# Walking a mixture-of-experts block schedule on TensorE with a hardware loop of eight blocks in place of straight code

## The chip, the cores and the metric

One core of a Trainium2 chip runs the whole program. The metric is the device time of one execution in microseconds (us); lower is better.

## The reference

A layer norm and cross attention over 154 context rows, then a second layer norm and a mixture of eight experts, of which each of the 2 x 1024 rows takes its best two:

```python
x = x + _L0_xattn_ref(_layernorm(x), ctx_1024, ...)        # 16 heads, ALiBi
x = x + _L0_ffn_ref(_layernorm(x), Wg, bg, W1, b1, W2, b2)
...
gate_scores = softmax(x @ Wg + bg); topk_scores, topk_idx = top_k(gate_scores, 2)
for e in range(8):                                          # 256 -> 1024 -> 256
    h = gelu(x @ W1[e] + b1[e]);  y = h @ W2[e] + b2[e]
    output = output + y * combine_w[..., e:e + 1]
```

## The kernel before, in words

The program is written by hand, with one instruction stream per engine and semaphores between them. It has two stages.

**Stage one** (to about 215 us) does the attention and the gate in tiles of 128 rows. Each row is written twice into `xlist`, a list per expert in device memory. VectorE then works out a schedule: 39 blocks (`NBLK`) of 128 rows, each of one expert. For block t, `sched_i[0, 1, t]` holds its expert. Only the running program knows these numbers.

**Stage two** walks the 39 blocks; the change touches only this stage. In step t

- SyncE loads the rows of a block from `xlist` (queue line L524),
- TensorE transposes the rows of block t + 2 (`turn_rows`, four matmuls, line L1320), and in eight rounds f does the first product of block t + 1 (`up`, six matmuls of 128 columns) and the second product of block t (`down`, one matmul of 512 columns and one of 256); all of these carry line L1084,
- ScalarE copies the transposed rows (L777) and takes the gelu (L785), four tiles of 128 columns per half block,
- VectorE splits the result into two half-precision parts (L1040, L1042) and weighs the product of the last block (L1059 to L1066),
- GpSimd adds the weighed rows to the output with an indirect DMA (L630).

The weights of all experts lie in SBUF. `up` and `down` address them with a register: `experts` (L336) loads the expert numbers of the coming steps from `sched_i` into registers with one TENSOR_LOAD, and before most matmuls an address is worked out by one FUSED_REGOPS (shown as ISA in the program's order). Such instructions, the waits that stand alone (EVENT_SEMAPHORE), and register arithmetic (ALU_OP, shown as REGISTER_ALU) are run by the engine's sequencer, which also hands the matmuls on.

Two helpers walk the blocks. `blocks` writes an entry of steps, a hardware loop `Fori` whose body has `size` steps, and a last group of four; it is used by ScalarE, VectorE, SyncE and GpSimd with a body of four, and loads expert numbers in each group. In its body the step number is a register, so what a wait compares with is worked out by register arithmetic. `straight` writes every step out, with a load of expert numbers for each 22 steps; only TensorE uses it. A step of TensorE waits for `xt_in` and `xT_done` (rows here, rows copied), `h_done` (the bank of `up` is free), `yb_d` (the bank of `down` is free) and `hh_lo` (VectorE has split a half).

Of the kernel before, what the change touches and what calls it, by code (L numbers as in the profile page):

```python
# [19 lines left out]
NBLK = (2 * B * NQ - E) // P + E  # L20
# [131 lines left out]
def program(nc, x, w1, w2, bias2, pack_a, wq, pack_v, pack_o, b_qk, c32_in, c16_in, kink_in, ids_in, q_rows, k_row, out):  # L152
# [12 lines left out]
    with ExitStack() as ctx:  # L165
# [167 lines left out]
        def experts(eng, t, n):  # L333
            first = max(t, 0) if isinstance(t, int) else t
            n = min(t + n, NBLK) - first if isinstance(t, int) else n
            _, values = nc.values_load_multi_w_load_instructions(sched_i[0:1, 1, ds(first, n)], engines=[eng.engine],  # L336
                                                                 min_val=0, max_val=E - 1,
                                                                 skip_runtime_bounds_check_because="the schedule holds no more than E - 1")
            return [None] * (first - t if isinstance(t, int) else 0) + list(values)

        def blocks(step, eng, first, ahead=None, size=4):
            def group(t, n, slot):
                known = None if ahead is None else experts(eng, t, n + ahead)
                for k in range(n):
                    step(t + k, (slot + k) % 4, *([] if ahead is None else [known[k:]]))

            group(first, 3 - first, first % 4)
            with eng.Fori(3, NBLK - 3 - size, size) as t:
                group(t, size, 3)
            group(NBLK - 4, 4, 3)  # L350

        def straight(step, eng, first, ahead=None, most=NBLK):

            t = first
            while t < NBLK:
                n = min(most, NBLK - t)
                known = None if ahead is None else experts(eng, t, n + ahead)
                for k in range(n):
                    step(t + k, (t + k) % 4, *([] if ahead is None else [known[k:]]))
                t += n  # L360

        def pad_lists(eng, which):
            eng.wait_ge(s.n_done, 1)
            eng.wait_ge(s.padid, 1)
            _, lengths = nc.values_load_multi_w_load_instructions(cnt_i[0:1, 0, which[0]:which[-1] + 1], engines=[eng.engine],
                                                                  min_val=0, max_val=B * NQ,
                                                                  skip_runtime_bounds_check_because="a list's length")
            for e, length in zip(which, lengths):
                eng.dma_start(xlist[ds(length + e * LIST, P), :], pad_rows[:].bitcast(i32)).then_inc(s.pads, 16)
# [4 lines left out]
        def _(sp):  # L374
# [144 lines left out]
            def load_block(t, slot):  # L519
                _, (r,) = nc.values_load_multi_w_load_instructions(sched_i[0:1, 0, ds(t, 1)], engines=[sp.engine], min_val=0, max_val=XROWS - P,  # L520
                                                                   skip_runtime_bounds_check_because="a block of a list or of the spare rows")
                wait_alone(sp, s.xT_ps_d, t - 3)
                wait_alone(sp, s.ex_d, t - 3)
                sp.dma_start(block_rows[slot].bitcast(i32), xlist[ds(r, P), :]).then_inc(S[f"xt_in{slot}"], 16)  # L524
# [557 lines left out]
        def _(pe):  # L1082
# [266 lines left out]
            def step(t, slot, e):  # L1349
# [8 lines left out]
                for f in range(FC):  # L1358
                    if ahead:
                        up(t + 1, f, w1e, 1 - slot % 2)  # L1360
                    if here:
                        down(t, f, w2e, slot % 2)

            straight(step, pe, -2, 1, 22)


_NAMES = ["x", "w1", "w2", "b2", "pack_a", "wq", "pack_v", "pack_o", "b_qk"]
# [16 lines left out]
```

## Time and profile before

| | us |
|---|---|
| median of three runs | 463.74 |
| lowest and highest | 463.05, 464.29 |
| the profiled execution, its own time | 463.05 |
| its span, first to last instruction | 461.0 |
| stage two on TensorE, from its first transposes to its last product | 224 to 450 |

The mean granted clock of TensorE is 0.962 of 2.4 GHz in that execution. Line numbers are those of the kernel before. PE is TensorE's matmul, PEld its weight load, DVE VectorE, ACT ScalarE, POOL GpSimd, SP SyncE; a q behind a name (PEldq, ACTq) is the engine's sequencer. In lines of the chain and of the timeline the first number is the start in us from the span's start, the second the duration. "Idle" names how long an engine stood before an instruction and what ended that; "issue" means that nothing in the profile ended it, so the engine had no instruction in hand.

### The profile page before, as it was taken

Reading aid. Unit: us, or ns where it says so; the run is one execution under the profiler, and the core shown is the slowest. Engines: PE = TensorE matmul, PEld = TensorE weight load, DVE = VectorE, ACT = ScalarE, POOL = GpSimd, SP = SyncE. Lnnn points to the kernel's source line nnn. Section 1 sums busy time; section 2 is a strip of 40 time slices with the busy share of each in tenths; the row PEclk is TensorE's granted clock in tenths of the full one; section 3 lists DMA queues with packets and bytes.
Section 4 is the critical chain, followed back from the end, with each engine's and each line's share of the span. In section 5 each row is a group of like instructions: output and inputs, shape, how many; then the busy total and the mean of one; then the engine's idle time right before and its main releaser. Section 6 shows DMA issues by size and latency. Waiting matters only on the chain.

```text
span 461.0 us, 16023 instructions
## 1 busy us (share of the span) xinstructions
PE 404.9 (88%) x5037; PEld 317.0 (69%) x5037; DVE 313.9 (68%) x849; ACT 241.4 (52%) x625; POOL 196.7 (43%) x337
## 2 busy tenths in 40 slices
PE   5879898899999999961599999999989999999980
PEld 3656666666677777841477777788767877777760
DVE  6577899999988776655166666666665666666661
ACT  2438677777777555742245454444444444444530
POOL 3201488888887645777012222222222222222331
PEclk9989999999999999995699999999999999999996
DMA  7568587777777633443323222222222232222210
GB/s 265 114 176 264 166 279 205 231 213 198 204 215 210 195 94 117 141 139 110 86 37 49 45 48 47 48 49 40 47 43 43 41 55 40 48 48 33 25 14 0
DMA packets 53993, 50.98 MB, mean 111 GB/s; under 512 B 24352, under 2 KB 47904, under 8 KB 53792
## 3 DMA queue, kind: packets, MB, share of 16 engines
q1 hardware_dynamic: 46152, 41.06, 31.6%
q0 software_dynamic: 7152, 8.47, 10.8%
q8 instruction: 46, 0.75, 0.7%
q10 hardware_dynamic: 624, 0.54, 0.4%
q14 instruction: 19, 0.16, 0.1%
HBM read 33.73 MB, written 17.50 MB: 111 GB/s over the span
## 4 chain that ended last, share of the span: by engine, by line
PE 47%; DMA 1%; issue 1%; DVE 1%; POOL 1%; SPq 0%; ACT 0%; ACTq 0%; DVEq 0%; POOLq 0%
PE ps L1084 45%; PE ps L1320 2%; DMA xlist<-rows,pos 1%; DMA area<-xlist 0%; POOL out L630 0%; DVE area L1042 0%; POOL xlist L599 0%; ACT area L785 0%; DVE area L1040 0%; SPq L520 0%; SPq L524 0%; DVE o L1062 0%; DVE o L1059 0%; DVE xn L1059 0%; DVE xn L1062 0%
## 5 line engine op out<-in xcount | busy, mean ns | idle before, releaser
L1084 PE MATMUL ps<-area,wts 128*128 128x128 f16 (+1 forms) x2896 | 193.7, 240 | 0.0
L1084 PEld LDWEIGHTS ps<-area,wts 128*128 (+1 forms) x2896 | 155.3, 102 | 39.1 <-issue 0.7
L1084 PE MATMUL ps<-wts,area 128*128 x624 | 151.9, 327 | 1.7 <-DVE area L1042 1.7
L785 ACT ACTIVATE area<-ps,late 128x128 f32<-128x128 f32 x312 | 88.9, 368 | 104.9 <-PE ps L1084 104.9
L1040 DVE TENSOR_SCALAR area<-area 128x512 f16<-128x512 f32 x78 | 33.1, 424 | 64.2 <-ACT area L785 64.1
L630 POOL DMA_INDIRECT out<-o,row_id x20 | 31.4, 1572 | 97.0 <-issue 67.3
L1084 PE MATMUL ps<-area 128*128 128x128 f16 (+3 forms) x832 | 67.1, 235 | 4.3 <-DMA area<-qd 2.1
L630 POOL DMA_INDIRECT out<-xn,row_id x19 | 30.1, 1586 | 76.6 <-issue 65.2
L1084 PEld LDWEIGHTS ps<-area 128*128 128x128 f16 (+1 forms) x832 | 51.6, 103 | 14.4 <-issue 5.1
L656 ACT ACTIVATE area<-ps 128x512 f32<-128x512 f32 x80 | 47.3, 594 | 23.8 <-PE ps L1084 22.0
L882 DVE TENSOR_REDUCE mx<-ps 128x3 f32<-128x462 f32 (+1 forms) x96 | 53.3, 577 | 7.3 <-PE ps L1084 7.0
L1042 DVE SCALAR_TENSOR_TENSOR area<-area 128x512 f16<-128x512 f32 x78 | 54.0, 692 | 2.7
L1084 PEld LDWEIGHTS ps<-wts,area 128*128 128x128 f16 x624 | 43.1, 97 | 7.0 <-issue 2.4
L867 DVE SCALAR_TENSOR_TENSOR wts<-stage,wts 128x1024 f16<-128x1024 f32 x32 | 38.7, 1209 | 2.4 <-ACT wts L650 2.4
L599 POOL DMA_INDIRECT xlist<-rows,pos x32 | 33.2, 1037 | 13.1 <-issue 9.0
L1084 PE MATMUL ps<-wts 128*128 128x128 f32 (+3 forms) x176 | 31.1, 329 | 6.0 <-DMA wts<-in_pack_a 4.7
L650 ACT ACTIVATE wts<-stage 128x1024 f16<-128x1024 f32 x32 | 33.3, 1044 | 0.0
L1084 PEld LDWEIGHTS ps<-wts 128*128 128x128 f32 (+1 forms) x176 | 26.1, 212 | 10.4 <-DMA wts<-in_pack_a 4.7
L777 ACT COPY area<-ps 128x512 f16<-128x512 f16 x39 | 23.3, 597 | 14.4 <-PE ps L1320 7.3
L547 POOL TENSOR_SCALAR rs<-mv 128x1 f32<-128x1 f32 x16 | 12.5, 782 | 41.3 <-DVE mv L805 38.6
L1320 PE MATMUL ps<-c,area 128*128 128x128 f16 x156 | 15.5, 223 | 11.8 <-DMA area<-xlist 10.3
L1320 PEld LDWEIGHTS ps<-c,area 128*128 128x128 f16 x156 | 11.9, 99 | 17.0 <-DMA area<-xlist 10.6
(123 smaller groups left out, 430.3 us busy)
## 6 DMA issues: line engine op xcount, KB each, us to landing
stage<-in_w SPq DMA_DIRECT2D x32, 512.0 KB, 4.2
area<-xlist SPq DMA_DIRECT2D x39, 130.0 KB, 2.1
area<-qd SPq DMA_DIRECT2D x16, 256.0 KB, 3.5
qd<-wts SPq DMA_DIRECT2D x48, 64.0 KB, 3.1
area<-in_x SPq DMA_DIRECT2D x16, 128.0 KB, 4.7
out<-area SPq DMA_DIRECT2D x16, 128.0 KB
xlist<-pad_rows SPq DMA_DIRECT2D x11, 130.0 KB, 2.8
area<-in_b SPq DMA_DIRECT2D x1, 1024.0 KB, 6.3
```

Source lines behind the costliest of these rows:

```text
L599: pool.indirect_dma_start(out=xlist, out_offset=bass.IndirectOffsetOnAxis(ap=pos[:, q, c:c + 1], axis=0), in_=rows[:, q, :].bitcast(i32), ...
L630: pool.indirect_dma_start(out=out_rows, out_offset=bass.IndirectOffsetOnAxis(ap=row_id[:, slot:slot + 1], axis=0), in_=ysb[slot % 2][:], i ...
L650: nc.scalar.activation(unit_place(u, 0), staged(u), ACT.Copy, scale=SW).then_inc(s.w_hi, 1)
L656: nc.scalar.activation(dst, ps[:, 3 + (NS * t + k) % 2, :], ACT.Exp, scale=1.0 / S_SCORE).then_inc(s.p_done, 1)
L777: nc.scalar.copy(xT[par], xT_ps[par]).then_inc(s.xT_done, 1)
L785: last = nc.scalar.activation(h32[par][:, c * P:(c + 1) * P], h_ps[par][m][:, f * P:(f + 1) * P], ACT.Gelu_apprx_tanh, bias=b1T[:, ds(e * ...
L867: dve.scalar_tensor_tensor(out=unit_place(u, 1), in0=staged(u), scalar=SW, in1=unit_place(u, 0), op0=ALU.mult, op1=ALU.subtract).then_inc( ...
L882: dve.tensor_reduce(mx[:, first:first + n], ps[:, (NG * t + g) % 3, 0:n * KW].rearrange("p (h k) -> p h k", h=n)[:, :, 0:NK], AX.X, ALU.ma ...
L1040: dve.tensor_scalar(hh_[par][:, 0, cols], h32[par][:, cols], S_H, None, ALU.mult).then_inc(s.hh_hi, 1)
L1042: dve.scalar_tensor_tensor(out=hh_[par][:, 1, cols], in0=h32[par][:, cols], scalar=S_H, in1=hh_[par][:, 0, cols], op0=ALU.mult, op1=ALU.su ...
L1084: return nc.tensor.matmul(out_, lhsT, rhs, start=start, stop=stop, skip_group_check=skip)
L1320: last = nc.tensor.transpose(xT_ps[slot % 2][:, n * P:(n + 1) * P], xt[slot][:, n * P:(n + 1) * P], ident16)
```

## The change

TensorE's 41 steps (t = -2 to 38) are walked by `blocks` with a body of eight, and `straight` goes.

```diff
-        def straight(step, eng, first, ahead=None, most=NBLK):
-
-            t = first
-            while t < NBLK:
-                n = min(most, NBLK - t)
-                known = None if ahead is None else experts(eng, t, n + ahead)
-                for k in range(n):
-                    step(t + k, (t + k) % 4, *([] if ahead is None else [known[k:]]))
-                t += n
...
-            straight(step, pe, -2, 1, 22)
+            blocks(step, pe, -2, 1, 8)
```

The steps are now an entry (t = -2 to 2), a loop that runs four times over eight steps (t = 3 to 34) and a last group (t = 35 to 38). Expert numbers were loaded twice: 21 values ahead of t = -2 and 19 ahead of t = 20. They are now loaded six times: 4 values ahead of t = -2, 9 ahead of each of t = 3, 11, 19 and 27, and 4 ahead of t = 35. No other engine's instructions are changed in number or order.

On TensorE, this is how a step of the walk begins before, here the step t = 20 with the load of expert numbers ahead of it; every other step has the same rows without the first. (`c` and `area` are the identity matrix and the rows; `wts` the weights. A matmul that is shown with two waits, or an ISA with two, has a wait of its own ahead of it, which the order doesn't list.)

```order
L336 TENSOR_LOAD sched_i
L1320 MATMUL ps<-c,area 128x128 [waits xT_done,xt_in2]
L1320 MATMUL ps<-c,area 128x128 x3
L1084 ISA [waits h_done,xT_done]
L1084 MATMUL ps<-area,wts 128x128 x2
...
L1084 MATMUL ps<-area,wts 128x128
L1084 ISA [waits hh_lo,yb_d]
L1084 MATMUL ps<-wts,area 128x512
L1084 MATMUL ps<-wts,area 128x256
```

On TensorE, this is how the loop's body begins now, with its first step (the lines are ten lower, since ten lines of the file are gone):

```order
L348 UNCONDITIONAL_BRANCH
L348 ISA
L336 TENSOR_LOAD sched_i
L1307 ISA
L1310 MATMUL ps<-c,area 128x128 [waits xT_done,xt_in1]
L1310 MATMUL ps<-c,area 128x128 x3
L1316 REGISTER_ALU
L295 REGISTER_ALU [waits xT_done]
L1074 ISA [waits h_done]
...
L295 ISA
L1330 REGISTER_ALU [waits yb_d]
L1074 ISA [waits hh_lo]
```

The load has moved into the body, and three pieces of register arithmetic stand where two waits of their own stood. And this is the end of the body, where TensorE jumps back or goes on to the last group:

```order
L1074 MATMUL ps<-wts,area 128x512
L1074 MATMUL ps<-wts,area 128x256
L348 REGISTER_ALU
L348 COMPARE_AND_BRANCH
L336 TENSOR_LOAD sched_i
L1310 MATMUL ps<-c,area 128x128 [waits xT_done,xt_in1]
L1310 MATMUL ps<-c,area 128x128 x3
L1074 ISA [waits h_done,xT_done]
```

A counter and a jump have come in, and the last group begins with its own load. The body of eight steps has 544 matmuls, each with its weight load, 325 ISA, 31 register operations, 8 waits of their own, one load and one jump: 1,454 instructions for the sequencer.

## Rows read from the trace of the kernel before

**Rows 1.** The page: busy time of each engine, and slices of 11.5 us
```profile
PE 404.9 (88%) x5037; PEld 317.0 (69%) x5037; DVE 313.9 (68%) x849; ACT 241.4 (52%) x625; POOL 196.7 (43%) x337
...
PE   5879898899999999961599999999989999999980
...
PEclk9989999999999999995699999999999999999996
```

**Rows 2.** The waits of PE from 229 to 437 us: in total, times, longest
```profile
PE ps L1320 <- issue: 1.5, 1, 1.5
PE ps L1084 <- DVE area L1042: 0.4, 1, 0.4
```

**Rows 3.** The chain that ended last, pieces from 300 to 353 us
```profile
303.53 5.38 PE ps L1084 x64
308.91 0.22 PE ps L1320 x4
309.13 5.41 PE ps L1084 x64
...
314.76 5.34 PE ps L1084 x64
...
337.27 5.38 PE ps L1084 x64
342.65 1.46 issue
344.11 0.38 PE ps L1320 x4
...
350.46 2.60 PE ps L1084 x31
```

**Rows 4.** Timeline of PE in a step without a load, from 263.6 us
```profile
264.01 0.50 PE L1084 MATMUL ps<-area,wts 128*128 128x128 f16 x6
264.44 0.50 PE L1084 MATMUL ps<-wts,area 128*128 x2
264.77 0.50 PE L1084 MATMUL ps<-area,wts 128*128 128x128 f16 x6
265.11 0.38 PE L1084 MATMUL ps<-wts,area 128*128 x1
```

**Rows 5.** Line L336 on the sequencers: count, then min/median/max ns, first and last start
```profile
L336 ACTq TENSOR_LOAD <-sched_i x10: 870/1116/1127, 218.5 to 429.4; - x10
...
L336 PEldq TENSOR_LOAD <-sched_i x2: 1857/2120/2382, 218.5 to 342.1; - x2
```

**Rows 6.** The same line from 425 to 432 us: the loads of ScalarE's and VectorE's last groups
```profile
L336 ACTq TENSOR_LOAD <-sched_i x1: 923/923/923, 429.4 to 429.4; - x1
```

**Rows 7.** ScalarE's timeline at a jump back, and (last row) at its last group
```profile
271.34 0.58 ACT L777 COPY area<-ps 128x512 f16<-128x512 f16 x1 [0.84 <-issue]
...
430.38 0.58 ACT L777 COPY area<-ps 128x512 f16<-128x512 f16 x1 [0.36 <-issue]
```

**Rows 8.** PE's sequencer from 246 to 428 us, 32 steps: lines L1084, L295, L1340
```profile
L1084 PEldq FUSED_REGOPS  x1280: 46/46/65, 246.0 to 427.9; - x183
...
L295 PEldq EVENT_SEMAPHORE  x64: 51/51/51, 246.5 to 423.0; - x64
...
L1340 PEldq EVENT_SEMAPHORE  x32: 51/51/51, 247.3 to 423.6; - x32
```

**Rows 9.** ScalarE's register arithmetic in its loop, line L781, same stretch
```profile
L781 ACTq ALU_OP  x64: 35/35/38, 249.0 to 426.6; - x64
```

**Rows 10.** Who waited for PE's line L1084 from 246 to 428 us (us, times)
```profile
  ACT area L785: 85.2, 64
```

**Rows 11.** The page: the queue of PE's instructions (packets, MB, share); a DMA issue
```profile
q8 instruction: 46, 0.75, 0.7%
...
area<-xlist SPq DMA_DIRECT2D x39, 130.0 KB, 2.1
```

## The prediction, written before the changed kernel ran

> **What bounds the kernel now.** I read the page first. TensorE is busy 404.9 of 461.0 us and its slices stand at 9 from the twentieth on, at full clock [rows 1]. The waits then say who holds it up in the walk over the blocks: from 229 to 437 us it stood once for 1.5 us with nothing in hand, and once for 0.4 us for VectorE, at the start [rows 2]. The other engines wait for TensorE: ScalarE 85.2 us in 64 waits, 1.3 us each time [rows 10]. So in this stage TensorE's own stream is the path. A microsecond that its sequencer adds reaches the end, unless matmuls already handed on cover it. The chain gives the rhythm: 303.53 to 314.76 us is two steps, 11.23 us, or 5.62 us each. From 337.27 to 350.46 us, two steps with the load of 19 expert numbers between them, it is 13.19 us [rows 3].
>
> **The loads of expert numbers.** The load at t = 20 lasts 1.857 us (the shorter of TensorE's two) [rows 5]. It cost 13.19 - 11.23 = 1.96 us. The gap itself is only 1.46 us [rows 3], so 0.40 us of the load lay under matmuls in hand; 0.50 us more went behind the gap, while the sequencer had no lead. A reload thus costs its duration plus 0.10 us. The load of 21 values ahead of t = -2 starts at 218.5 us and lasts 2.382 us [rows 5]. It ends at 220.9, and stage two's first transposes, which wait for their rows, come at 224. Making it 4 values gives nothing.
>
> The loop has four loads of 9 values, which no row shows. ScalarE's loads of 5 values last 1.116 us (the median of its ten) [rows 5], its last one with 4 values 0.923 us [rows 6], and TensorE's with 19 values 1.857 us. A line from 5 to 19 values gives 1.33 us for 9. ScalarE's step of 0.193 us for one value more would give 1.89 us, which the 19-value row caps at 1.86. The bounds are 1.12 and 1.86; I take 1.6, midway between the two readings, because the 9-value lists start at odd places as ScalarE's do, while the 19-value list starts at an even one. On registers there is a rule in the Trainium skill, page "Runtime: NRT & Kernel Launch", section "Instruction fetch mechanics": a TENSOR_LOAD costs about 200 ns a register even in bulk. The rows show 223 ns a value for 5 and 98 ns a value for 19, so it fits the small load and not the large one. By it 9 values would be an estimated 1.8 us, and my sum 0.8 us more.
>
> **The jump.** On ScalarE, with the same `blocks` helper, the engine stands 0.84 us at a jump back and 0.36 us at the last group, where nothing jumps [rows 7]. Of the 0.48 us between them 0.19 us is the longer load (1.116 less 0.923). That leaves 0.29 us for the jump, the counter and the address of the load. TensorE's entry into the loop has the address too and an unconditional jump. I take 0.3 us for each of the four passes; bounds 0.2 and 0.4.
>
> Four passes at 1.6 + 0.1 + 0.3 = 2.0 us make 8.0 us. The last group's load of 4 values costs 0.92 + 0.10 = 1.0 us. The load at t = 20 goes, and with it 1.96 us. **Sum of this part: +7.1 us**, with bounds 4 x (1.12 + 0.1 + 0.2) + 1.0 - 1.96 = +4.7 and 4 x (1.86 + 0.1 + 0.4) + 1.0 - 1.96 = +8.5 us.
>
> **Register arithmetic in each step.** Before, the sequencer runs (1280 + 64 + 32) / 32 = 43 instructions of its own a step [rows 8]. In the body it is 40 address operations, one wait and 30 / 8 = 3.75 arithmetic operations, and a few at the first step: about 45. An arithmetic operation is 35 ns on ScalarE [rows 9]; a wait on TensorE's sequencer is 51 ns and an address operation 46 ns [rows 8]. Is there cover? In the timeline of a step, the first six matmuls of `up` take 0.43 us until `down` starts (264.01 to 264.44), the next six 0.34 us (264.77 to 265.11) [rows 4]. The 0.09 us sits where two waits of their own stand ahead of and behind the six. So at the start of each step the sequencer is already the slower one, and one more operation costs about 0.045 us there. In that place three operations take the place of two waits (two of two at every fourth step): +0.045 us. The fourth stands ahead of `hh_lo` in the middle of a step, where matmuls follow each other without a gap; half of it hidden, that is +0.02 us. 32 steps x 0.065 = **+2.1 us**. The lower bound is 0, if arithmetic is as much cheaper than a wait as it is more numerous; the upper one is 5.62 / 43 = 0.13 us for each of two added operations if the sequencer sets the pace everywhere, 8.4 us. I take the near row's price, since most rounds show no gap, and hold more than about 5 us for unlikely.
>
> **What hides and what doesn't.** `straight` and `blocks` hand over the same matmuls with the same waits; banks, slots and lists are unchanged. The waits that now sit on register operations hold up TensorE's sequencer, and behind them stand only TensorE's own matmuls; the semaphores are ready long before, as TensorE waits for none of them [rows 2]. ScalarE's and VectorE's own loads at every fourth step stay covered, as TensorE, which they feed, comes later and not sooner. The stop of 2 us is a small share of the 45 us between two of them, so I leave the clock at full.
>
> **The sum.** The profiled execution took 463.05 us for a span of 461.0. 463.05 + 7.1 + 2.1 = 472.3 us; this execution is the fastest of the three, 0.69 us under their median of 463.74. Against the median it is **472.9 us**, 2.0% slower. The part's bounds give 463.74 + 4.7 = 468.4 and 463.74 + 8.5 + 5 = 477.2 us.
>
> **Rival one: code has to be fetched again at each jump back.** TensorE's instructions come by a queue of their own: 46 packets for 0.75 MB [rows 11], so 16 KB or 256 instructions each. The page counts 5037 matmuls and as many weight loads [rows 1], and 46 x 256 = 11,776 fits these with the sequencer's own. The body of 1,454 instructions is 5.7 packets, and a jump back goes over all of them. If the first is gone by then, TensorE stands for a fetch: a packet takes 0.7% of 16 x 461 us / 46 = 1.12 us, and with what a DMA needs from issue to landing (2.1 us for rows of `xlist` [rows 11]) I price it at 2.1 us. Three jumps back make +6.3 us: 472.9 + 6.3 = **479.2 us**. For it: the packets cover about the whole program once, so the code is not all held from the start. Against it: the four other engines jump back too, and ScalarE's stop there is explained by its load; but its body is far shorter. The Trainium skill, same page and section, says that a taken branch to a place outside the current two-page window forces such a fetch, but also that TensorE's store is larger than the other engines', 2048 instructions. Whether a body is kept while the code runs past it no row here shows; I rate the kept body higher, as 5.7 packets are few.
>
> **Rival two: not slower.** The body has two waits fewer in each step. If the 0.09 us at the start of a step [rows 4] is due to those waits alone and arithmetic of 35 ns hides, 32 x 0.09 = 2.9 us come back. If a load also costs TensorE 98 ns a value, 9 values take 0.88 us, of which 0.40 is covered: five such stops of 0.5 us are 2.5 us against the 1.96 us that go. The sum is -2.4 us, **461.3 us**. It decides if one arithmetic operation takes under half of a wait and a load of 9 is cheaper than ScalarE's of 5. The 1.116 us row speaks against the second half, and the jump would have to be free too.
>
> **Rival three: the sequencer sets the pace in the whole step.** Each of two more operations costs up to 0.13 us: +8.4 in place of +2.1 us, **479.2 us**. Against it: 0.34 us for six matmuls in the later rounds is their rate at full clock, without gaps.
>
> **How the numbers follow.** The forecast has 0.66, the fetch 0.17, the sequencer everywhere 0.07, a loop that costs less than the lower bound but still over 0.3% 0.04, within 0.3% 0.03, and faster 0.03. About 0.3% is what a measurement of this kernel can tell from no change. The range goes from the lower bound of the forecast to just above the two dearer rivals: 468.5 to 480 us.
>
> **What the profile of the changed kernel would show.** Five gaps marked "issue" ahead of the transposes, near t = 3, 11, 19, 27 and 35, about 45 us apart: 1.5 us or so at the passes and 0.5 us at the last group. Under the first rival the gaps at t = 11, 19 and 27 are about 2 us longer than the one at t = 3, and the instruction queue has as many packets as before. Without it the packets fall from 46 to some 26. TensorE's loads of 9 values should last 1.6 us. Steps inside the body should take 5.65 to 5.7 us in place of 5.62. I am wrong if 9 values load in about a microsecond, if steps inside the body keep 5.62 us, or if a gap appears that a load doesn't explain.

## The result and the profile after

| | before | with the loop of eight |
|---|---|---|
| median of four runs, us | 464.01 | 478.84 |
| lowest and highest, us | 463.05, 464.99 | 474.83, 480.38 |
| span of the profiled execution, us | 461.0 | 476.4 |
| mean granted clock of TensorE | 0.962 | 0.949 |

The changed kernel takes 1.031 times as long (95% interval 1.024 to 1.038). The page, in the lines that answer to [rows 1] and [rows 11] (slices are 11.9 us now, and lines of the file are ten lower than before):

```profile
PE   5878898999999999931989999899989997999980
...
PEclk9989899999999999975898999899989998999996
...
q8 instruction: 29, 0.48, 0.4%
```

TensorE's slices dip four times in the walk, at its stops, and the clock dips with them; before, the clock was flat there and the slices dipped once. The instruction queue has fallen from 46 packets to 29. The waits of PE from 225 to 460 us, against [rows 2]:

```profile
PE ps L1310 <- issue: 10.2, 5, 2.4
PE ps L1310 <- DMA area<-xlist: 0.4, 1, 0.4
PE ps L1074 <- DVE area L1032: 0.3, 1, 0.3
```

Five stops of 10.2 us in place of one of 1.5. The chain that ended last, around the stops ahead of t = 3 and t = 19 (start, us, what), against [rows 3]:

```profile
242.39 5.41 PE ps L1074 x64
247.80 2.17 issue
250.45 6.92 PE ps L1074 x64
257.59 5.28 PE ps L1074 x64
...
346.22 2.38 issue
348.98 7.16 PE ps L1074 x64
356.36 5.28 PE ps L1074 x64
361.86 5.28 PE ps L1074 x64
```

Two things are new. The 64 matmuls behind a stop take about 7 us in place of 5.4. After them they take 5.28, which before only the 64 at 236.10 us did, in the walk's first steps. Stretches of the changed kernel, with the granted clock in the third place from the end:

```profile
249.90:252.80 2.90, 2.83 (x20) 1.90 (x21) 0.37 (x1) 0.59 (x1) 1.71 (x1) 0.54 0.20 17
252.80:257.00 4.20, 4.20 (x49) 3.48 (x48) 1.15 (x3) 1.14 (x4) 0.00 (x0) 0.91 0.13 19
...
397.00:400.40 3.40, 3.15 (x23) 2.42 (x24) 0.34 (x1) 0.59 (x1) 1.55 (x1) 0.52 0.14 14
400.40:404.00 3.60, 3.60 (x47) 2.92 (x45) 1.16 (x3) 1.14 (x4) 0.00 (x0) 1.00 0.00 0
```

Behind each of the four stops of over 2 us TensorE works at about half clock, 1.2 GHz, for some 3 us and then at 2.4 GHz again. The sequencer's loads and jumps (count, min/median/max ns):

```profile
L336 PEldq TENSOR_LOAD <-sched_i x6: 912/2170/2188, 219.7 to 442.8; - x6
...
L348 PEldq COMPARE_BRANCH  x4: 83/218/242, 296.8 to 442.6; - x4
```

A load of 9 values lasts 2.17 to 2.19 us, and a jump back 0.22 to 0.24 us.

**Where the 15.4 us of span went.** I take a step as the time from the start of its first transposes to the next step's, read from the timeline. (The chain counts an overlap to what ran before, so its transposes start up to 0.2 us later.) Before, a step of the walk is 5.63 us.

| part of the walk | each, us | against before, us |
|---|---|---|
| five steps that end in a stop | 7.96, 8.47, 8.15, 8.16, 6.63 | +11.2, less 1.6 of the one stop of before: +9.6 |
| five steps behind a stop | 7.24, 7.67, 7.38, 6.95, 5.92 | +7.0, less 0.3: +6.7 |
| the other six of pass one | 5.50, 5.50, 5.68 to 5.80 | +0.2 |
| the other six of passes two to four | 5.50, the last 5.60 | -2.0 |
| all ahead of t = 2 | | +0.8 |
| the rest | | +0.1 |

The +0.8 us lies ahead of any edited step and is of the size by which equal kernels differ.

### The profile page after: what moved, and what is told of

Read it like the earlier page. It is cut to its first block, busy times and chain, and to the rows that moved or that the text cites. A ratio compares the mean times of both kernels' runs of the same rounds, so it can differ in the third digit from the quotient of the medians.

```text
span 476.4 us, 16113 instructions
## 1 busy us (share of the span) xinstructions
PE 411.7 (86%) x5037; PEld 321.7 (68%) x5038; DVE 314.1 (66%) x849; ACT 241.7 (51%) x625; POOL 196.7 (41%) x337
## 3 DMA queue, kind: packets, MB, share of 16 engines
q0 software_dynamic: 7152, 8.47, 10.5%
## 4 chain that ended last, share of the span: by engine, by line
PE 44%; issue 3%; DMA 3%; DVE 2%; POOL 1%; SPq 0%; ACT 0%; POOLq 0%; DVEq 0%; ACTq 0%
PE ps L1074 43%; PE ps L1310 2%; DMA out<-o,row_id 1%; DMA out<-xn,row_id 1%; DMA xlist<-rows,pos 1%; DMA area<-xlist 0%; POOL out L620 0%; DVE area L1032 0%; DVE xn L1049 0%; POOL xlist L589 0%; ACT area L775 0%; DVE o L1052 0%; DVE area L1030 0%; DVE xn L1052 0%; DVE o L1049 0%
## 5 line engine op out<-in xcount | busy, mean ns | idle before, releaser
L1074 PE MATMUL ps<-area,wts 128*128 128x128 f16 (+1 forms) x2896 | 197.6, 243 | 0.0
L1074 PEld LDWEIGHTS ps<-area,wts 128*128 (+1 forms) x2896 | 158.5, 103 | 41.2 <-issue 2.9
L1074 PE MATMUL ps<-wts,area 128*128 x624 | 154.8, 332 | 1.9 <-DVE area L1032 1.6
L1074 PEld LDWEIGHTS ps<-wts,area 128*128 128x128 f16 x624 | 46.9, 99 | 6.0 <-issue 3.2
L1074 PE MATMUL ps<-wts 128*128 128x128 f32 (+3 forms) x176 | 32.5, 340 | 6.0 <-DMA wts<-in_pack_a 4.7
L1310 PE MATMUL ps<-c,area 128*128 128x128 f16 x156 | 15.8, 226 | 20.2 <-issue 10.2
L537 POOL TENSOR_SCALAR rs<-mv 128x1 f32<-128x1 f32 x16 | 11.9, 742 | 41.2 <-DVE mv L795 38.2
```

Source lines behind the costliest of these rows:

```text
L1074: return nc.tensor.matmul(out_, lhsT, rhs, start=start, stop=stop, skip_group_check=skip)
L1310: last = nc.tensor.transpose(xT_ps[slot % 2][:, n * P:(n + 1) * P], xt[slot][:, n * P:(n + 1) * P], ident16)
```

## The experiments

In these texts "the stop" is the gap that a load makes in TensorE's work, marked "issue". Each kernel was timed beside the kernel before on its own chip; ratios are against that. The kernel before has a median of 463.0 to 465.1 us on these chips, so times of different experiments compare by their ratios.

**Written out, the same loads.**

```diff
-            blocks(step, pe, -2, 1, 8)
+            at_t = -2
+            for n in (5, 8, 8, 8, 8, 4):
+                known = experts(pe, at_t, n + 1)
+                for k in range(n):
+                    step(at_t + k, (at_t + k) % 4, known[k:])
+                at_t += n
```

> TensorE's steps stand in the same groups (5, 8, 8, 8, 8, 4) with the same loads of 9 expert numbers at t = 3, 11, 19, 27, but all written out: no loop, no register arithmetic, no jump. Theory A (the loads make the stop and the stop costs half the clock for some microseconds after it; a body that has run once is walked 0.12 us a step faster): the stops and the clock stay, the 0.12 us on 24 steps and three jumps of 0.3 us go: 478.8 + 2.9 - 0.9 = 480.8 us, and every step without a stop takes 5.6 us. Theory B (the loop, its arithmetic and jumps cost the time): falls to 463.7 + 4 x 2.3 + 1.0 - 2.0 = 472 us or less.

472.94 us, ratio 1.021 (1.016 to 1.025). The loads last the same 2.17 us, but the stops are 1.75 to 1.86 us, and only one of four costs clock. Its chain around that one:

```profile
294.78 1.86 issue
296.64 0.38 PE ps L1310 x4
297.03 7.14 PE ps L1074 x64
304.17 0.22 PE ps L1310 x4
304.39 5.28 PE ps L1074 x64
```

The steps behind the other three take 5.89 to 5.99 us. The time is theory B's within the noise (472 us), but both theories are half right. The loads alone, with no loop, are nearly 10 of the 15 us. The loop puts the rest on top: longer stops, by about 0.5 us, and three more stops that lose the clock. And this shows that the steps of 5.50 us are not due to the loop: they come here in straight code, right behind the half-clock step, and otherwise only at the start of the walk. Theory A's "kept body is faster" is thus no explanation of the 5.50.

**Body of sixteen.**

```diff
-            blocks(step, pe, -2, 1, 8)
+            blocks(step, pe, -2, 1, 16)
```

> The loop's body has sixteen steps, about 2,900 instructions (11 packets of 256), and two passes with loads of 17 values. If a body is kept only up to some size below this: the instruction queue has about 46 packets again, steps of the second pass take 5.6 us, and a jump back (one) may cost a fetch of 1 to 2 us. If it is kept: about 35 packets and 5.5 us a step in the second pass. Time: 463.7 + 2 x 2.2 + 1.0 - 2.0 = 467.2 us if the clock holds at stops of 1.8 us, 471 us if each costs 1.9 us of lost clock too.

484.82 us, ratio 1.046 (1.042 to 1.050). Here is the fetch that rival one described:

```profile
q8 instruction: 48, 0.79, 0.7%
```

```profile
L348 PEldq COMPARE_BRANCH  x2: 83/1878/3672, 345.8 to 447.5; - x2
```

The one jump back takes 3.67 us in place of 0.22, and with its load the stop is 7.9 us. The packets are 48: the second pass fetched its code again. Loads of 17 values last 4.1 and 4.2 us, 0.24 us a value as with 9, where my sum had 2.2 us for a whole pass. The time misses both of my sums (467.2 and 471 us) by far. Steps take 5.7 to 5.9 us in both passes, apart from the few of 5.50 right behind half clock.

**Body of four.**

```diff
-            blocks(step, pe, -2, 1, 8)
+            blocks(step, pe, -2, 1, 4)
```

> The body has four steps, eight passes with loads of 5 values, 1.12 us on ScalarE. Theory A: stops of 1.1 to 1.4 us, shorter than the 1.46 us of the kernel before that left the clock at full, so no clock is lost: 463.7 + 8 x 1.5 + 1.0 - 2.0 - 28 x 0.12 = 471.3 us, below the loop of eight although it has twice the stops. If any stop costs the clock: 8 x 1.9 us more, 486 us. Theory B: twice the jumps and loads, above the loop of eight.

481.37 us, ratio 1.036 (1.029 to 1.044). Theory A's 471.3 us does not hold. Theory B, slower than the loop of eight, stays open, as the two intervals overlap. Loads of 5 values last 1.23 us and the stops are 1.2 to 1.5 us. Two of the eight stops lost the clock (steps of 7.67 and 7.63 us behind them), though the one stop of 1.46 us before did not. The main miss is in theory A's sum: I had left out the 0.4 us that a step behind a stop takes longer even at full clock (6.0 us), and counted on steps of 5.50 us where they take 5.60. There are 27 packets: the body is kept.

**TensorE kept at work during the load.**

```diff
-            blocks(step, pe, -2, 1, 8)
+            def walked(t, n, slot, filled):
+                if filled:
+                    for _ in range(FILL):
+                        mm(ps[:, 7, 384:512], ident, ident, True, True, True)
+                known = experts(pe, t, n + 1)
+                for k in range(n):
+                    step(t + k, (slot + k) % 4, known[k:])
+
+            FILL = 8
+            walked(-2, 5, 2, False)
+            with pe.Fori(3, NBLK - 11, 8) as t:
+                walked(t, 8, 3, True)
+            walked(NBLK - 4, 4, 3, False)
```

> The loop of eight with eight single-precision matmuls of 128 columns into an unused part of a PSUM bank ahead of each load of 9 values, so that TensorE works for about 1.7 to 2.2 us while its sequencer loads; their result is not used. Theory A: the clock stays at full behind the loads and the 1.9 us a stop go, 478.8 - 7.6 = 471 us, while the load lasts 2.2 us as before. If the lost clock is no part of it: 479 us or, with the added matmuls not covered, up to 487 us.

475.81 us, ratio 1.027 (1.022 to 1.031). The largest gap is 0.8 us, the loads last 2.17 us as before, and the clock no longer falls:

```profile
PEclk9998999999999999975899999999999999999997
```

The four steps behind the stops take 6.00 to 6.09 us in place of 6.95 to 7.67. So the clock cost the changed kernel 29.2 - 24.2 = 5.0 us in these steps. The median is only 3 us lower, and the two intervals overlap, so the gain shows in the steps and not in the time alone. No step of 5.50 is left behind the stops; the steps take 5.73 to 5.84 us in pass one and 5.60 in the later ones. So what follows half clock gives part of its cost back: two steps at 0.27 us and fifteen at 0.10 us, an estimated 2 of the 5.0 us, which leaves the 3 us.

**No addresses to work out.** TensorE takes block t as of expert t mod 8.

```diff
-            straight(step, pe, -2, 1, 22)
+            for t in range(-2, NBLK):
+                step(t, t % 4, [t % E, (t + 1) % E])
```

> Straight code as before, but TensorE takes block t as one of expert t mod 8, so it loads no expert numbers and works out no addresses (40 FUSED_REGOPS a step fall away). What is left out is that the products use the scheduled expert's weights. Theory C (TensorE's sequencer sets the pace of 5.62 us a step, the matmuls alone need 5.50): every step takes 5.50 us and the load's 2.0 us go: 463.0 - 2.0 - 39 x 0.12 = 456.3 us. Theory D (5.50 us steps come from somewhere else, such as another engine's lateness): steps stay at 5.62 us and the time is 461.0 us.

457.39 us, ratio 0.985 (0.979 to 0.991). Every step from t = 1 on takes 5.50 us. Its chain:

```profile
303.66 0.22 PE ps L1320 x4
303.88 5.28 PE ps L1084 x64
309.16 0.22 PE ps L1320 x4
309.38 5.28 PE ps L1084 x64
```

This is theory C: 5.50 us is the matmuls' own time, and the 5.62 of before is the sequencer's. Nor are matmuls that are addressed with a register slower in themselves: behind half clock the changed kernel's steps, with all their addresses, take 5.50 us too. It also settles that the output DMAs and the other engines, which the chain of the changed kernel names in some steps of pass one, can keep up with 5.50 us.

**Sixteen values from an even place.** Each pass loads from t - 3, which is a multiple of eight, and uses nine of the values, from the fourth on. VectorE sets place 39 of the list to zero, since the last pass reads it too.

```diff
-            blocks(step, pe, -2, 1, 8)
+            def walked(t, n, slot, known):
+                for k in range(n):
+                    step(t + k, (slot + k) % 4, known[k:])
+
+            walked(-2, 5, 2, experts(pe, -2, 6))
+            with pe.Fori(3, NBLK - 11, 8) as t:
+                walked(t, 8, 3, experts(pe, t - 3, 16)[3:])
+            walked(NBLK - 4, 4, 3, experts(pe, NBLK - 4, 5))
```

> The loop of eight, each pass loading 16 values from t - 3 on, so from a place that is a multiple of eight, in place of 9 from t on. If a load costs 0.24 us a value whatever its place, it lasts 3.9 us, the stop 4 us, and the time is 478.8 + 4 x 1.7 = 485.6 us. If an even start makes it cheap, as with 19 values in 1.86 us before, it lasts 1.6 us or less, and the time is at most 478.8 - 4 x 0.6 - some lost clock = 470 to 476 us.

472.01 us, ratio 1.016 (1.010 to 1.022). The load of 16 values is half as long as that of 9:

```profile
L336 PEldq TENSOR_LOAD <-sched_i x6: 906/1108/1124, 219.9 to 435.8; - x6
```

The stops are 1.15 to 1.4 us, and none lost the clock. This one change takes back almost half of what the change cost. Without half-clock steps the pace is plain to see: 5.72 to 5.80 us a step in pass one, 5.60 in passes two to four, 29 packets.

**One value a step, in the loop and in straight code.** The straight version is shown; in the loop a pass starts with two values, and each later step loads one more in the same way.

```diff
-            straight(step, pe, -2, 1, 22)
+            known = [None, None]
+            for t in range(-2, NBLK):
+                step(t, t % 4, known)
+                known = [known[1]] + (experts(pe, t + 2, 1) if t + 2 < NBLK else [None])
```

> The loop of eight, but a pass starts with a load of 2 values and each later step loads one value (SyncE's loads of one last 0.28 us). TensorE has about 0.4 us of work in hand at a step's end, so no stop over 0.5 us is left and the clock stays at full. Theory C: the sequencer has no slack, so each load of one value costs its 0.28 us and its address more: 5.6 + 0.35 = 5.95 us a step, 463 - 2 + 39 x 0.33 + 4 x 0.8 = 477 us. Theory D: the loads are hidden, steps 5.5 to 5.6 us, 463 us or below.

> Straight code as before, with a load of one value in each step in place of loads of 21 and 19. Theory C: 5.62 + 0.28 = 5.9 us a step, 463 - 2 + 39 x 0.28 = 472 us. Theory D: the load is covered by matmuls in hand, 461 us.

483.28 us (ratio 1.042, 1.036 to 1.048) and 475.95 us (1.025, 1.019 to 1.032). Both miss theory D. The loop is slower than theory C's sum too; in straight code that sum, 472 us or 1.9% over the kernel before, lies just inside the interval. In straight code a load lasts 0.30 us and a step 6.0 us, 0.38 more than before; in the loop steps take 6.0 to 6.3 us. As I read it, the 0.4 us of work in hand at a step's end covers nothing here, because a sequencer that sets the pace has no time to win it back before the next load.

**A cheaper reload in straight code.** 24 values ahead of t = -2; ahead of t = 23, 15 or 16 values from place 24 on. The version with 15 is shown; the other also sets place 39 to zero.

```diff
-            straight(step, pe, -2, 1, 22)
+            known = experts(pe, -2, 26)
+            for t in range(-2, 23):
+                step(t, t % 4, known[t + 2:])
+            late_ = known[25:]
+            tail = experts(pe, 24, 15)
+            step(23, 3, [late_[0], tail[0]])
+            for t in range(24, NBLK):
+                step(t, t % 4, tail[t - 24:])
```

> Straight code with 24 expert numbers loaded ahead of t = -2 (hidden while TensorE waits for its rows) and 16 values from place 24 on ahead of t = 24, in place of 19 from place 20. If 16 values from an even place cost 1.11 us and each further one 0.25 us (16 + 3 = 1.86 us, 16 + 5 = 2.38 us before), this load lasts 1.11 us and the stop costs 1.2 in place of 1.96 us: 0.75 us less than the kernel before, 463.3 us or so. If the cost goes by the number alone (98 ns a value): 1.6 us, 0.3 us less.

> The same with 15 values from place 24 in place of 16. If the cheap load needs 16 values: 0.24 us for each, 3.6 us, a stop of 3.3 us that may cost the clock too, 2 to 4 us slower than the kernel before. If the even place is what makes it cheap: 1.1 us as with 16, and the time of that kernel.

463.15 us, ratio 0.998 (0.996 to 1.001), and 463.38 us, 0.998 (0.996 to 1.001). The load of 16 lasts 1.12 us and the one of 15 lasts 1.587 us; the stops are 0.8 and 1.1 us in place of 1.46. So 15 values from place 24 cost neither what 16 do nor 0.24 us each: the number counts too, and the larger one is the cheaper. Both lie where a 0.3% measurement ends. It is the right direction, but not shown to beat the kernel before.

**A longer stop in straight code, twice.** The first try adds a load of 4 values whose result nothing uses; the second, which is shown, moves the second load one step on.

```diff
-            straight(step, pe, -2, 1, 22)
+            straight(step, pe, -2, 1, 23)
```

> The straight code of before with a second load, of 4 values, ahead of the 19 at t = 20, its values not used: the stop lengthens from 1.5 to about 2.5 us, with nothing else changed. If a longer stop costs the clock, the step behind it takes 7 us or more in place of 5.96, followed by some steps of 5.50 us: 1.0 us for the load plus about 1.4 us, 466 us. If the clock holds: 465 us.

464.38 us, ratio 1.001 (0.999 to 1.004). The trace holds only two loads for TensorE, the second of 1.847 us, so the added one is not in the program that ran. This tells nothing of stops, only that two equal kernels agree to 0.1% here, with an interval of 0.25% to either side.

> The straight code of before, with the second load one step later: 18 values from place 21 in place of 19 from place 20. The place is odd, as in the loop. If an odd place costs 0.24 us a value (9 in 2.17 us, 17 in 4.1 us), the load lasts 4.3 us in place of 1.86 and the stop about 3.9 us: 2.4 us more than before, and with the clock lost behind it 1.4 us or more besides, 467 to 468 us, with some steps of 5.50 us behind the slow one. If the place doesn't matter in straight code: 1.8 us and the time of before.

467.85 us, ratio 1.010 (1.006 to 1.015), as expected. With one value fewer, from place 21 in place of 20, the load takes 4.295 us in place of 1.857, 2.3 times as long (the shorter one in this line is the load of 22 values ahead of t = -2):

```profile
L336 PEldq TENSOR_LOAD <-sched_i x2: 2672/3484/4295, 219.4 to 348.3; - x2
```

```profile
348.85 3.94 issue
352.79 0.59 PE ps L1320 x4
353.38 6.47 PE ps L1084 x64
359.85 0.22 PE ps L1320 x4
360.07 5.28 PE ps L1084 x64
365.35 0.22 PE ps L1320 x4
365.57 5.28 PE ps L1084 x64
```

The half-clock step of 6.89 us is followed by four steps of 5.50 and then the old 5.62, in straight code.

## Why the prediction was right and where it was wrong

The direction and the place were right: loads of expert numbers at t = 3, 11, 19, 27 and 35 stop TensorE, no more than about 0.4 us of each is covered, and the kernel is slower. The measured 478.84 us lies in the range, 5.9 us above the forecast. That it does is partly luck: it is above the upper bound of the forecast's own parts (477.2), in the room that the range kept for rivals one and three (both 479.2), and neither of their mechanisms brought it there. What did, the lost clock, stood in the sum with nothing. By steps:

- **"I take 1.6" for a load of 9 values**: it lasts 2.17 us, above my upper bound of 1.86. That bound was the 19-value row, and it was no bound: 18 values from place 21 take 4.3 us. ScalarE's step of 0.193 us a value was the better row, and I had capped it. Four loads: +2.3 us. The Trainium skill, "Runtime: NRT & Kernel Launch", section "Instruction fetch mechanics", has about 200 ns a register; the loads of 5, 9, 17 and 18 values from odd places come near it, at 0.24 us each, and those of 15 to 24 from even places do not, at 0.07 to 0.12.
- **The jump, 0.3 us**: the stops are 2.4 us behind a jump, 2.2 at the loop's entry and about 1.8 in the written-out kernel with the same loads. So a jump costs 0.6 us and the entry 0.4, above my bounds at the jumps; +1 us in all.
- **"I leave the clock at full"**: wrong, and the largest miss. All four stops of over 2 us lost it, 5.0 us in the steps behind them. I had judged by the share of idle time over 45 us; what the runs show is that one gap of 2.2 us is enough. What a stop costs the step behind it at full clock was sized well: 0.50 us taken, 0.42 in the filled loop.
- **Register arithmetic, +2.1 us**: right in kind for code on its first pass, where steps take 5.78 us and not 5.62: 0.16 us a step, over twice my price. In the passes over kept code they take 5.60. What I had not seen is that running the kept body again gives back what the arithmetic costs. In the changed kernel half clock adds steps of 5.50 on top, and the group came out at -1.8 us.
- **Rival one, the fetch**: not here. 29 packets and jumps of 0.22 us show a kept body of 1,454 instructions. With a body of about 2,900 it is there, 3.67 us at the jump, more than the 2.1 I had priced. That price had left out one of its own two parts: 1.12 us for a packet and 2.1 us from issue to landing are 3.2 us.
- **Rival three, the sequencer sets the pace everywhere**: nearer to the truth than its chance of 0.07 said. The matmuls alone would take 5.50 us. Its price of 0.26 us a step did not come, though: 0.16 in pass one, nothing in the later ones. My argument against it, six matmuls in 0.34 us without gaps, showed only that the loss is bunched in a few places of a step.
- **Rival two, not slower**: excluded. A load of 9 values takes 2.17 us and not the 0.88 it needed, and the arithmetic does not hide in first-pass code.

With the measured sizes the forecast's own +9.2 us (472.9 less the time before) becomes 9.2 + 2.3 (loads) + 1 (jumps) + 5.0 (clock) - 3.9 (arithmetic, -1.8 for +2.1) = 13.6 us against a measured 14.8. The -1.8 us holds the steps of 5.50 that follow half clock, so the two terms belong together.

Where the steps of 5.50 us come from can be read in the trace of the changed kernel. At half clock the matmuls are slower than the sequencer, so the sequencer gets ahead of them, and at full clock it uses this lead up. The lead is the time from the register arithmetic ahead of the first `down` (line L1330) to that matmul, here in the second pass, behind the half-clock step t = 11:

| step | arithmetic starts, us | first `down` starts, us | lead, us | step takes, us |
|---|---|---|---|---|
| t = 12 | 306.9 | 307.89 | 1.0 | 5.50 |
| t = 13 | 312.9 | 313.39 | 0.5 | 5.50 |
| t = 14 | 318.5 | 318.89 | 0.4 | 5.51 |
| t = 15 | 324.1 | 324.40 | 0.3 | 5.50 |
| t = 16 | 329.7 | 329.90 | 0.2 | 5.51 |
| t = 17 | 335.3 | 335.49 | 0.2 | 5.60 |

In the trace of before it is 0.2 us in a step of the walk (the wait in that place starts at 264.2 us for a matmul at 264.44), which is thus what stays when there is no lead. That fits how many steps of 5.50 follow: two in pass one, where the sequencer's own pace is 5.78 us, four in the straight code with a long stop, where it is 5.62, and five in the passes over kept code, where it is 5.60. They follow every half-clock step, in the loop and in straight code. The only others in a kernel with addresses to work out are a step or two at the start of the walk, and there too TensorE comes from half clock (in the trace of before, 0.50 until 228 us).

## What to carry to other kernels

A gap in TensorE's work costs more than its length: here a stop of 2.4 us cost 1.3 us more in clock, of which an estimated 0.5 us came back in the steps after it, so price the steps behind it too. Before a row is used as an upper bound, ask whether it differs in something else than size; here the place that a register load starts from mattered more than whether it has 9 values or 16. And an engine that is busy all the time may still be fed at its sequencer's pace: a run with the address arithmetic left out tells how far it is from its own.

## What the runs showed of the hardware that I had not expected

- **Register loads on TensorE.** From odd places: 1.23 us for 5 values, 2.17 for 9, 4.1 for 17, 4.3 for 18. From even ones: 1.11 for 16, 1.59 for 15, 1.86 for 19, 2.4 for 21 and for 24, 2.67 for 22. All the even places tried are multiples of four, so it may take more than an even one, and among them more values are not always dearer. Four values take 0.91 us from place 0 and 1.0 from place 35, so for few values it makes little difference. Why is open.
- **Clock.** No stop of 0.8 to 1.1 us lost it, nor those of 1.15 to 1.4 in the loop that loads 16. Two of eight stops of 1.2 to 1.5 us in the loop of four did, one of four of 1.75 to 1.86, and all seven of 2.2 us or more. The two in the loop of four were 1.46 us long, while one of 1.48 in the same execution kept the clock, so length alone does not decide. With matmuls in the gap none did. What does stays open. It may also be why the changed kernel's runs spread over 5.5 us and those of before over 1.9; that is not shown, since only one execution of each has a trace.
- **Code.** A body of 1,454 instructions is kept by TensorE between passes and one of about 2,900 is not. First-pass steps of the loop take 5.78 us and kept ones 5.60, so taking in new code costs a tight sequencer 0.18 us a step even where no jump waits for it. That it is the code and not the early place in the walk shows in the body of sixteen, whose second pass is fetched again and keeps 5.75 to 5.82 us once the few steps of 5.50 are over.
